# Last mixture of experts: rows sorted by chosen expert into 17 tiles, expert matrices gathered by index

## The edit

The last mixture no longer runs all rows through all experts. It sorts them.

- Counting (TensorE, `L3f.cum`): with a strictly triangular matrix `ltri` and a matrix of ones, matmuls on the two-expert masks give each row's place within each expert, and how many rows each expert has. DVE turns that into tiles of 128 slots an expert: `r_tiles`, the expert of each of the 17 tiles (`ex_row` holds the table rows 128 x expert + lane), and each row's two slots (`ex_at`). Seventeen tiles are run whatever the counts.
- Scatter: POOL writes each normalised row to two places of `xs_d` in HBM, ten indirect DMAs of 125 rows of 2 KiB; `xs_d` was cleared at the program's start.
- Per tile: POOL gathers the tile's four matrices (128 rows of 8 KiB of four tables in HBM, one indirect DMA each, three buffers for each matrix), SP loads the 128 rows, TensorE turns them, computes three gates in row form (bias by a matmul with K = 24 of bf16 parts, then four f32 matmuls), ACT and DVE form the hidden rows, TensorE turns them, and computes the output rows; DVE copies them out and SP stores them to `ys_d` in HBM. The tiles are interleaved: gate i of tile j, turned hidden of j-1, gate g of j, output of j-1, turned rows of j+1, gate o of j.
- At the end POOL gathers each row's two outputs back (ten indirect DMAs of 125 rows), DVE adds them with their weights, and SP stores X.
- The bias table is split to three bf16 parts beside the second last mixture (eight DVE instructions ahead of its `norm_x`), and the bias columns of this mixture are gone from `cols`.

The 32 weight loads on SP are gone; 68 gathers on POOL are new.

```diff
-for _e in range(9):
-    if _e < 8:
-        WEIGHTS += [(f"L3_wi{_e}", 4, 512, f"L3f.i{_e}"), (f"L3_wg{_e}", 4, 512, f"L3f.g{_e}"),
...
+            sp.wait_ge(ex_scattered, 16 * 2 * NT)
+            for j in range(EX + 1):
+                if j < EX:
+                    if j >= 2:
+                        sp.wait_ge(*full(f"L3f.x{j - 2}", 0))
+                    sp.dma_start(ex_x[j % 2], xs_d[128 * j:128 * j + 128, :]).then_inc(ex_x_in[j % 2], 16)
+                if j >= 3:
+                    sp.wait_ge(*evacd(f"L3f.y{j - 3}"))
+                    sp.dma_start(ys_d[128 * (j - 3):128 * (j - 2), :], ex_y[(j - 3) % 2]).then_inc(ex_stored[(j - 3) % 2], 16)
...
+            pool.dma_start(xs_d.rearrange("(j p) f -> p j f", p=128),
+                           blank.unsqueeze(1).to_broadcast([128, EX, D])).then_inc(pad_out, 16)
...
+                def fetch(q, j):
+                    if j >= 3:
+                        pool.wait_ge(*full(f"L3f.{q}{j - 3}", 0))
+                    pool.indirect_dma_start(ex_w[q][j % 3], None, io["L3_table_" + q],
+                                            bass.IndirectOffsetOnAxis(ap=ex_row[:, j:j + 1], axis=0)
+                                            ).then_inc(ex_w_in[q][j % 3], 16)
+                pool.wait_ge(ex_routed, 1)
+                fetch("i", 0)
+                pool.wait_ge(ex_routed, 2)
+                for i in range(2 * NT):
+                    pool.indirect_dma_start(xs_d, bass.IndirectOffsetOnAxis(ap=ex_at[:, i:i + 1], axis=0),
+                                            xn[:, i % NT, :], None).then_inc(ex_scattered, 16)
+                for j in range(EX):
+                    for q in "igoy":
+                        if (q, j) != ("i", 0):
+                            fetch(q, j)
...
-                for e in range(9):
-                    if e < 8:
-                        for x, wname in (("i", f"L3_wi{e}"), ("g", f"L3_wg{e}"), ("o", f"L3_wo_{e}")):
...
+                def gate(q, j):
+                    o = begin(f"L3f.{q}{j}", 0)
+                    at = 512 * "igo".index(q)
+                    w = ex_w[q][j % 3].rearrange("p (c n) -> p c n", c=KC)
+                    nc.tensor.matmul(o[:, 0:D], ex_pick[:, j:j + 1].to_broadcast([24, 128]), ex_bias[:, at:at + D],
+                                     start=True, stop=False)
+                    pe.wait_ge(ex_w_in[q][j % 3], 16 * (j // 3 + 1))
+                    for c in range(KC):
+                        ins = nc.tensor.matmul(o[:, 0:D], ex_xT[j % 2][:, c, :], w[:, c, :], start=False, stop=(c == KC - 1))
+                    ins.then_inc(tile_full, 1)
...
+                turn_x(0)
+                pe.wait_ge(ex_routed, 3)
+                for j in range(EX + 1):
+                    if j < EX:
+                        pe.wait_ge(*evacd(f"L3f.x{j}"))
+                        gate("i", j)
+                    if j:
+                        turn_hid(j - 1)
+                    if j < EX:
+                        gate("g", j)
+                    if j:
+                        out_rows(j - 1)
+                    if j + 1 < EX:
+                        turn_x(j + 1)
+                    if j < EX:
+                        gate("o", j)
...
+                turned_x(0)
+                for j in range(EX):
+                    dve.wait_ge(*evacd(f"L3f.i{j}"))
+                    dve.wait_ge(*evacd(f"L3f.g{j}"))
+                    make(V.tensor_tensor(ex_i, ex_i, ex_g, ALU.mult), f"L3f.cell{j}")
+                    if j:
+                        expert_rows(j - 1)
+                    if j + 1 < EX:
+                        turned_x(j + 1)
+                    dve.wait_ge(*evacd(f"L3f.o{j}"))
+                    dve.wait_ge(*made(f"L3f.tc{j}"))
+                    make(V.tensor_tensor(ex_hid, ex_o, ex_i, ALU.mult), f"L3f.hid{j}")
+                expert_rows(EX - 1)
+                st.after()
+                for t in range(NT):
+                    dve.wait_ge(ex_back[t], 32)
```

More of the change, by code:

```diff
@@ L688, in _ @@
                 scatter_all(2, dense_d, e_cell, e_bias)
+            if last >= 8:
+                pool.dma_start(eb_src, io["L3_bias"]).then_inc(eb_moved, 16)
+                st.done(nc.gpsimd.memset(ltri, 1.0))
+                st.done(nc.gpsimd.memset(none8, 0.0))
+                st.done(nc.gpsimd.iota(lane, [[0, 1]], base=0, channel_multiplier=1, allow_small_or_imprecise_dtypes=True))
+                st.after()
+                make(nc.gpsimd.affine_select(out=ltri, in_=ltri, compare_op=ALU.is_gt, fill=0.0, base=0,
+                                             pattern=[[1, R]], channel_multiplier=-1), "L3f.consts")
             if last >= 5:
@@ L1259, in _ @@
                 router("L3f.lg", xnT, 3, 8)
+                pe.wait_ge(*made("L3f.consts"))
+                pe.wait_ge(*made("L3f.hots"))
+                hots = sm[0:R, 4, :, :]
+                o = begin("L3f.cum", 0)
+                nc.tensor.matmul(o[0:R, 0:8 * NT], ltri, hots.rearrange("p t e -> p (t e)"), start=True, stop=False)
+                for t in range(NT - 1):
+                    nc.tensor.matmul(o[0:R, 8 * (t + 1):8 * NT].rearrange("p (t e) -> p t e", e=8), ones[0:R, 0:R],
+                                     hots[:, t, :].unsqueeze(1).to_broadcast([R, NT - 1 - t, 8]),
+                                     start=False, stop=(t == NT - 2))
+                mm_all(o[:, 512:520], [(ones[0:R, :], hots[:, t, :]) for t in range(NT)]).then_inc(tile_full, 1)
                 pe.wait_ge(*made("L3f.prob"))
@@ new lines, in turn_hid, with out_rows @@
+                def turn_hid(j):
+                    o = begin(f"L3f.th{j}", 0)
+                    pe.wait_ge(*made(f"L3f.hid{j}"))
+                    for c in range(KC):
+                        ins = nc.tensor.transpose(o[:, 128 * c:128 * c + 128], ex_hid[:, 128 * c:128 * c + 128], ident[:, :])
+                    ins.then_inc(tile_full, 1)
+                def out_rows(j):
+                    o = begin(f"L3f.y{j}", 0)
+                    pe.wait_ge(*evacd(f"L3f.th{j}"))
+                    pe.wait_ge(ex_w_in["y"][j % 3], 16 * (j // 3 + 1))
+                    w = ex_w["y"][j % 3].rearrange("p (c n) -> p c n", c=KC)
+                    mm_all(o[:, 0:D], [(ex_hidT[:, c, :], w[:, c, :]) for c in range(KC)]).then_inc(tile_full, 1)
@@ new lines, in _ @@
+                st.done(V.tensor_scalar(r_expert, r_e, 7.0, None, ALU.min))
+                took(V.tensor_tensor(r_base, cum[0:R, 0:8 * NT].rearrange("p (t e) -> p t e", t=NT),
+                                     r_from[0:R, :].unsqueeze(1).to_broadcast([R, NT, 8]), ALU.add), "L3f.cum", 0)
+                st.after()
+                st.done(V.tensor_scalar(r_e, r_expert, 128.0, None, ALU.mult))
+                dve.wait_ge(*evacd("L3f.cum"))
+                for k in range(2):
+                    st.done(V.tensor_tensor(r_pick[:, k, :, :], r_base, sm[0:R, 2 + 3 * k, :, :], ALU.mult))
```

226 lines of the change are left out of this document (170 added, 56 removed), and 4 rows, old and new, of tables (MADE, TILES).

## The program it belongs to

```python
logits = x @ router_w + router_b
top_vals, top_idx = top_k(logits, 2)
rw = softmax(top_vals, axis=1)
# expert e, all in f32
gates = x @ Wi[e] + b[e]                    # i, f, g, o of 512 each
c = sigmoid(i) * tanh(g)
h = sigmoid(o) * tanh(c)
y_e = h @ Wo[e] + bo[e]
out = x_in + sum over the node's two experts of rw * y_e
```

## Baseline

| | |
|---|---|
| median of three runs | 4577.11 us (4576.07 to 4578.58) |
| profiled execution | 4578.24 us, its span 4576.5 us |
| TensorE (PE) busy | 4378.9 us, 96% |
| DVE, ACT, POOL busy | 2307.4, 1913.2, 361.8 us |
| mean TensorE clock | 0.968 of full |
| DMA | 139.46 MB, 30 GB/s over the span |
| chain that ended last | PE 93%, DVE 5%, ACT 1%, issue 1% |

### Its profile

The page is one execution under the profiler, slowest core; times in us unless marked ns, Lnnn a source line. Parts: engine busy times, 40 slices in busy tenths (PEclk is TensorE's granted clock), DMA queues, the critical chain, the costliest instruction groups (busy, mean ns, idle before and its releaser), DMA issues.

```text
span 4576.5 us, 140782 instructions
## 1 busy us (share of the span) xinstructions
PE 4378.9 (96%) x54972; PEld 2362.3 (52%) x54972; DVE 2307.4 (50%) x10628; ACT 1913.2 (42%) x7133; POOL 361.8 (8%) x351
## 2 busy tenths in 40 slices
PE   9888898999999999999999999999999998799999
PEld 7444454455555444466665444344446744555554
DVE  6424312666666666666666666566623534511111
ACT  0010111577777555677776555555522403011111
POOL 0000001000000222000000321023210001000000
PEclk9998899999999999999999999999998999799999
DMA  2010111520000000000000000000014202011111
GB/s 73 19 42 14 43 44 74 179 99 0 9 0 0 2 2 5 1 0 0 0 0 1 2 2 5 1 1 1 1 40 98 57 32 72 30 46 65 60 60 39
DMA packets 49649, 139.46 MB, mean 30 GB/s; under 512 B 25496, under 2 KB 33456, under 8 KB 38172
## 3 DMA queue, kind: packets, MB, share of 16 engines
q1 hardware_dynamic: 39325, 113.73, 7.6%
q0 software_dynamic: 10208, 24.08, 2.7%
HBM read 114.92 MB, written 22.60 MB: 30 GB/s over the span
## 4 chain that ended last, share of the span: by engine, by line
PE 93%; DVE 5%; ACT 1%; issue 1%; POOL 0%; DVEq 0%; ACTq 0%; POOLq 0%
PE PS L1007 48%; PE PS L724 33%; PE PS L1001 3%; PE PS L810 3%; PE PS L1065 2%; PE PS L755 1%; PE PS L1143 1%; PE PS L1193 1%; PE PS L1133 1%; PE PS L1123 1%; ACT BUF L1288 0%; PE PS L783 0%; DVE stats L1590 0%; DVE BUF L1686 0%; POOL BUF L599 0%
## 5 line engine op out<-in xcount | busy, mean ns | idle before, releaser
L1007 PE MATMUL PS<-BUF,ls_hid 128*1 128x256 f32 x40000 | 2317.6, 379 | 4.8 <-DVE ls_hid L2015 4.7
L1007 PEld LDWEIGHTS PS<-BUF,ls_hid 128*1 128x1 f32 x40000 | 1040.4, 83 | 1074.3 <-DVE ls_hid L2015 292.7
L1985 DVE STREAM_TRANSPOSE ls_turn<-PS 128x192 f32<-128x192 f32 x1250 | 478.9, 383 | 467.9 <-PE PS L1007 467.5
L1407 ACT ACTIVATE ls_th<-ls_pr 128x1 f32<-128x1 f32 x2500 | 600.7, 287 | 101.8
L724 PE MATMUL PS<-ring,BUF 128*125 128x512 f32 (+1 forms) x1440 | 619.5, 589 | 23.0 <-DVE BUF L1731 5.8
L724 PE MATMUL PS<-BUF,ring 128*128 128x512 f32 (+1 forms) x2176 | 599.4, 437 | 2.3 <-ACT BUF L1288 1.4
L724 PEld LDWEIGHTS PS<-BUF,ring 128*128 128x128 f32 x2176 | 332.4, 192 | 275.9 <-issue 273.7
L2015 DVE SCALAR_TENSOR_TENSOR ls_hid<-ls_gate,ls_th 128x1 f32<-128x1 f32 x2500 | 345.2, 149 | 234.0 <-ACT ls_th L1407 214.8
L724 PEld LDWEIGHTS PS<-ring,BUF 128*125 128x125 f32 x1440 | 270.6, 190 | 353.0 <-issue 333.3
L1400 ACT ACTIVATE ls_gate<-ls_turn 128x6 f32<-128x6 f32 x1250 | 265.6, 212 | 320.2 <-DVE ls_turn L1985 240.4
L1296 ACT ACTIVATE BUF<-PS,cols 128x625 f32<-128x625 f32 x130 | 101.5, 782 | 625.4 <-PE PS L724 622.5
(11 more groups left out here) (312 smaller groups left out, 3132.9 us busy)
## 6 DMA issues: line engine op xcount, KB each, us to landing
cell_bias<-BUF SPq DMA_DIRECT2D x5, 2441.4 KB
BUF<-cell_bias POOLq DMA_DIRECT2D x5, 2441.4 KB, 14.8
ring<-in_L_wo SPq DMA_DIRECT2D x11, 1024.0 KB, 4.9
ring<-in_L_wi SPq DMA_DIRECT2D x8, 1024.0 KB, 4.9
ring<-in_L_wg SPq DMA_DIRECT2D x8, 1024.0 KB, 4.9
ring<-in_L_wout SPq DMA_DIRECT2D x8, 1024.0 KB, 4.8
gate_inputs<-BUF SPq DMA_DIRECT2D x5, 1344.0 KB
BUF<-in_L_wh SPq DMA_DIRECT2D x4, 1024.0 KB, 12.7
```

Of the source, the lines that this page charges most:

```text
L1007: ins = nc.tensor.matmul(ls_sum[u][f][32 * q:32 * q + 1, :].rearrange("p (j n) -> p j n", j=4), ls_hid[:, c:c + 1], ls_half[:, q, c, :, f, :],
L1407: nc.scalar.activation(ls_th[:, f, c:c + 1], ls_pr[:, f, c:c + 1], ACT.Tanh, scale=0.5, bias=ls_pr[:, f, 2 + c:3 + c]).then_inc(ls_tanh[f], 1)
L1985: V.transpose(ls_turn[:, f, 2:8, :], ls_sum[u][f][:, 64:256].rearrange("p (g n) -> p g n", g=6)).then_inc(ls_turned[f], 1)
```

## A guess before measuring

The prediction took TensorE to bound the last mixture before and after. Gate start 4031.3 + loop 262.8 + clock 4 + tail 23.5 + small items 1.7 gave a 4323.3 us span, forecast as 4325 us, range 4312 to 4370.

## On the chip

Change in run time: -4.9%.

The changed kernel takes 4353.15 us (median of 4 runs, 4343.34 to 4356.80) where the kernel before takes 4577.53 (4 runs, 4576.07 to 4578.58): ratio 0.9507, 95% interval 0.9490 to 0.9523, 224 us less. The forecast was 4325 us, within 4312 to 4370; it was 28 us too low, and the result lies just above the band of 4314 to 4352 to which the prediction gave its 0.73. (Executions of either kernel differ by some 10 us, the kernel before took 4565.6 to 4578.8 in all of them, and in the traces of the changed kernel and its variants some 8 of these arise in the stages of layer 2 ahead of the change, where the granted clock between 3470 and 3490 is 0.50 in some and 0.64 to 0.74 in others, so experiments are compared by the length of their stages.)

A forecast was written before the change was run, and what follows sets the result against it.

The forecast's parts named there:

- the right end of the range: Gathers per tile: 423 GB/s, 11.2 us a tile, hidden under 15.35; the other end was 115 GB/s, 41 us.
- the last tile's 2.3 us: End of the tile loop: only the last tile's handovers are uncovered, 1.5 + 0.8 us.
- rival 1: Tile loop mildly supply-bound: gathers at 262 to 268 GB/s, 18.0 us a tile, 4357 to 4370, up to 4400; chance 0.13.
- rival 2: Tile loop latency-bound: ACT, DVE, TensorE chain not covered, 2.3 us exposed a tile, +39 us, 4364; chance 0.08.
- rival 3: Tile loop with gathers at 169 GB/s, as POOL loads of 2441 KB: 27.9 us a tile, 4538 us; chance 0.04.
- Rival 4: Tile loop saves more: transposes and bias matmuls fill gaps, 14.2 us a tile, 19 us less, 4306; chance 0.02.
- 3 bias matmuls of 512 bf16 columns: Each tile on TensorE: three gate bias matmuls, 0.23 us each by the one-hot loop's rate, 0.69 us.
- 13.72 + 0.92: Each tile on TensorE: 16 f32 matmuls of 512 columns take 13.72 us, eight 128x128 transposes 0.92 us.
- The clock term of +4: TensorE around the loop: lower clock after idling in the lead-in costs +4 us, ends 2 and 6.
- The lead-in: Before the tile loop: counting, slots, gather, scatters, load and transposes put the first gates at 4031.3, +16.7 us.
- The tail: After the last output matmul: copy, store, ten gathers-back, two multiply-adds and result store, 23.5 us where 3.5 stood.
- Small items: Ahead of the second mixture's layer normalisation: eight DVE instructions in five dependent steps add 1.7 us; early zero store 0.

The follow-up runs named there:

- fetch3: The changed kernel with matrices gathered only for tiles 0 to 2, later tiles multiplying by whatever the buffers hold: 4351.63 us.
- hold: The changed kernel with GpSimd waiting, after the ten scatters, for tile 0's rows in SBUF before any further gather of matrices: 4340.12 us.

## Afterwards

### Why the prediction was right, and where it was off

The direction, the bound and the size stood: TensorE full through 17 tiles, supply at 422 GB/s and hidden (I took the right end of the range, and the row with a POOL queue and 128 partitions was the right one to go by), ACT and DVE covered, no wait inside the loop but the last tile's 2.3 us, which the sum had, and the early zero store free (TensorE comes to the last transposes ahead of layer 2's experts at 3614.97, before at 3614.93). That 4353 lies within the range is in part luck: its upper end came from rivals 1 and 2, which didn't happen, and the four terms below together took the result out of the forecast's own band. Three of the prediction's signs of being right failed with it: tile starts 15.2 to 16 us apart (16.15), the first gate at 4030 to 4036 (4045.35) and some 23 us from the last matmul to the end (27.5). The DMA share of 0.65 to 0.75 (0.66) and TensorE near 100% held. Rivals 1, 2 and 3 are out, 1 and 3 by the window at 422 GB/s and by fetch3, 2 by a TensorE busy for 257.91 of 258 us. Rival 4's 14.2 us a tile isn't reached even without biases (14.61). The 31.3 us that the sum lacked, term by term:

- **"3 bias matmuls of 512 bf16 columns: 3 x 0.23 = 0.69 us" was the mis-sized term.** They cost 1.54. The rest of the tile was right: 13.72 + 0.92 = 14.64 forecast, 14.61 measured. I priced them by the column, from a loop of nothing but bf16 matmuls that all have 125 rows (53 to 512 columns), where a matmul of 24 rows between others of 128 doesn't occur. (The three terms of a tile add up to 15.33 or 15.34, not 15.35; it changes nothing.) With 0.80 us a tile the bias is 13.6 us of the loop's 15.1 (281.9 against 262.8 + 4). The clock term of +4 was 5.0: 3.2 on the first gate, 1.8 on the last rows (5.26 against 3.5).
- **The lead-in: first gate at 4045.35, not 4031.3 + 1.7.** Of 12.35 us, 1.75 come from the stage far ahead. Then the last scatter starts 3.6 later: 3.0 are GpSimd's 0.30 us between issues, which the 1.18 apiece left out (the starts are 1.49 us apart), 0.6 stand before the first gather. 2.7 are the landing of the last scatter, 7.2 in place of 4.5: five engines were in my sum, and with 128 rows it is 2.7, so the 125 rows are the cause (0.6 of it only beside the gathers). That they cost more than the 1.9 us of data that I gave them goes with the 143 more small packets of each transfer, but wasn't tried by itself. 4.0 are the load of x, 8.0 us in place of 4.0 behind the gathers; hold shows that this is contention, which I had put at 0.3 us. The last 0.3 are the transposes of x and their copy (the four took 1.09 us, 0.27 each and not 0.187).
- **The tail: 27.4 us, not 23.5.** The same 0.30 us, nine times, is 2.7, and the last gather-back landed in 6.1 us, not 4.5: together 4.3, less small items.
- **"Small items, +1.7": 3.45**, because the delay went with a lower clock in the stage behind it. I had priced the instructions, but not what the longer wait does to the stage that waits.

The four sum to 15.1 + 12.35 + 3.9 = 31.35 us, the 1.75 being in the second. All the large errors had one sign: each price was taken from a row where the operation ran undisturbed and among its like. (The handover from the last copy to the first gather-back came out 0.9 us shorter, 3.3 in place of 4.2.)

### What to carry to other kernels

A small matmul of another shape between large ones can cost more than its columns: here half a microsecond each, of which only 0.31 shows between its start and the next; take it out and look at its neighbours, and if VectorE has room let it add the bias. Price indirect DMAs by the spacing of their starts, not their busy time, give them 128 rows, and see whether bulk gathers queued ahead of a small load on the critical path lengthen it; holding them back helps only as long as the bulk isn't needed soon after. A fixed lead-in and tail (here 60 us around 17 tiles) came on top of this routing by index, and should be summed by hand-overs under load, not by landings alone.

### What the runs showed of the hardware

- An indirect DMA of 128 rows costs GpSimd less to issue (0.97 us) than one of 125 rows (1.18), and a scatter of it lands in 2.8 us against 6.2 to 6.6.
- A transfer of 125 rows of 2 KiB has 143 more packets under 512 B than one of 128 rows.
- Indirect gathers of 8 KiB rows on 128 partitions, with the row loads and stores beside them, hold 421 GB/s over 300 us.
- A load of 256 KB takes 2.7 us with no gathers beside it, 4.9 with two of 1 MB issued just before it and more behind, 8.0 with five before it and more behind.
- A 24-row matmul with a broadcast first operand among 128-row ones lengthens its neighbours by some 0.1 us each, in bf16 and in f32 alike.
- 1.1 us of added idle ahead of a stage cost 2.4 us more in it, at a granted clock of 0.50 in place of 0.60 (transposes) and 0.65 (router).
